# Last cross-attention of a four-layer block: where ScalarE copies the turned probabilities, and where TensorE turns the output

### What is the reference?

```python
def _L3_xattn_ref(x, cond, wq, bq, wkv, bkv, wp, bp):
    def _qdq(x):                      # int8 fake quantization along the last axis
        s = jnp.maximum(jnp.max(jnp.abs(x), axis=-1, keepdims=True) / 127.0, 1e-08)
        return jnp.clip(jnp.round(x / s), -127.0, 127.0) * s
    ...
    q = _qdq(x) @ _qdq(wq).T + bq     # 16 heads of 32
    kv = cond @ wkv.T + bkv
    ...
    attn = jax.nn.softmax(jnp.einsum('bnhd,bmhd->bhnm', q, k) * scale, axis=-1)
    o = jnp.einsum('bhnm,bmhd->bnhd', attn, v).reshape(B, N, C)
    return _qdq(o) @ _qdq(wp).T + bp
...
x = x + _L2_ffn_ref(_layernorm(x, axis=-1), L2_ffn_weight, L2_ffn_bias)
x = x + _L3_xattn_ref(_layernorm(x, axis=-1), ctx_2048, ...)
x = x + _L3_ffn_ref(_layernorm(x, axis=-1), L3_ffn_gate_cp, L3_ffn_up_cp, L3_ffn_down_cp)
```

### What was edited?

The list of steps is built anew. Within a pair the attention output is turned ("ot") after the product o and no longer between the scores and pT; TensorE and VectorE both follow. ScalarE gets a list of its own, `act_steps`, in which the copy of the odd turned probabilities (pT, two pairs earlier) stands ahead of the pair's two exponentials (s). No operation is added or removed.

```diff
--- before.py
+++ after.py
@@ -2289,15 +2289,15 @@
             NPAIR = NH // 2
 
 
-            steps = []
+            steps, act_steps = [], []
             for p in range(NPAIR):
-                steps.append(("s", p, 1))
-                if p == 3:
-                    steps.append(("ot", 0, 2))
-                steps.append(("pT", p - 2, 1) if p >= 2 else ("pT", NPAIR + p - 2, 2))
-                steps.append(("o", p - 3, 1) if p >= 3 else ("o", NPAIR + p - 3, 2))
-                steps += {1: [("norm", 0, 0)], 2: [("xi", 0, 0)], 3: [("xiT", 0, 0), ("oi", 0, 2)], 4: [("q", 0, 0)],
-                          5: [("oiT", 0, 2)], 6: [("qT", 0, 0), ("y", 0, 2)]}.get(p, [])
+                scores = ("s", p, 1)
+                turned = ("pT", p - 2, 1) if p >= 2 else ("pT", NPAIR + p - 2, 2)
+                rest = [("o", p - 3, 1) if p >= 3 else ("o", NPAIR + p - 3, 2)]
+                rest += {1: [("norm", 0, 0)], 2: [("xi", 0, 0)], 3: [("ot", 0, 2), ("xiT", 0, 0), ("oi", 0, 2)],
+                         4: [("q", 0, 0)], 5: [("oiT", 0, 2)], 6: [("qT", 0, 0), ("y", 0, 2)]}.get(p, [])
+                steps += [scores, turned] + rest
+                act_steps += [turned, scores] + rest
             even_order, odd_order, out_order = [], [], []
             for kind, j, lag in steps:
                 if kind == "pT":
@@ -2427,7 +2427,7 @@
 
             def act(act):
                 for i in range(NB + 2):
-                    for kind, j, lag in steps:
+                    for kind, j, lag in act_steps:
                         b = i - lag
                         if not 0 <= b < NB:
                             continue
```

### What did one profiled run look like?

The page is one execution under the profiler, slowest core; times in us unless marked ns, Lnnn a source line. Parts: engine busy times, 40 slices in busy tenths (PEclk is TensorE's granted clock), DMA queues, the critical chain, the costliest instruction groups (busy, mean ns, idle before and its releaser), DMA issues.

```text
span 2268.5 us, 28005 instructions
## 1 busy us (share of the span) xinstructions
PE 2112.2 (93%) x10300; PEld 1226.3 (54%) x10300; DVE 1119.7 (49%) x2457; ACT 840.2 (37%) x1741; POOL 180.8 (8%) x464
## 2 busy tenths in 40 slices
PE   8999999999999799999999999897788788888999
PEld 3555545555666344555555555565344355556665
DVE  1333455347121675555655556586365466664221
ACT  1233223321111354544545445454222245543331
POOL 0001010000000111110101100110100100000000
PEclk9999999999999999999999999998899899999999
DMA  5354443261631501200000001300103112110000
GB/s 226 132 195 182 172 157 138 119 242 48 197 125 47 226 24 43 97 27 21 21 21 27 22 21 33 136 18 15 32 20 129 50 53 76 63 61 11 11 11 14
DMA packets 60312, 185.08 MB, mean 82 GB/s; under 512 B 10578, under 2 KB 29010, under 8 KB 54463
## 3 DMA queue, kind: packets, MB, share of 16 engines
q1 hardware_dynamic: 58451, 145.55, 18.6%
q0 software_dynamic: 1728, 37.75, 4.3%
HBM read 124.61 MB, written 49.50 MB: 77 GB/s over the span
## 4 chain that ended last, share of the span: by engine, by line
PE 80%; DVE 11%; ACT 4%; issue 3%; DMA 1%; SPq 1%; POOL 0%; DVEq 0%; ACTq 0%; POOLq 0%
PE psum L120 57%; PE psum L113 8%; PE psum L1550 5%; PE psum L2605 4%; PE psum L1595 4%; DVE small L2484 2%; ACT WK L2442 1%; PE psum L1138 1%; DVE R L1305 1%; PE psum L2411 1%; DVE R L1304 1%; DMA R<-in_wkv 1%; DVE WK L319 1%; DVE small L296 0%; DVE WK L1295 0%
## 5 line engine op out<-in xcount | busy, mean ns | idle before, releaser
L120 PE MATMUL psum<-R,WK 128*125 128x512 f32 (+10 forms) x3158 | 1079.2, 488 | 28.9 <-DMA WK<-in_ctxT 7.5
L120 PEld LDWEIGHTS psum<-R,WK 128*112 128x112 f32 (+4 forms) x3158 | 514.4, 171 | 535.8 <-issue 418.0
L113 PE MATMUL psum<-small,WK 112*125 112x112 f32 (+5 forms) x2036 | 280.4, 267 | 93.6 <-ACT WK L2448 28.5
L113 PEld LDWEIGHTS psum<-small,WK 112*125 112x125 f32 (+5 forms) x2036 | 228.4, 155 | 185.4 <-issue 81.3
L120 PE MATMUL psum<-WK,R 128*32 128x128 f32 (+4 forms) x1880 | 260.6, 346 | 25.4 <-DMA WK<-d_cd 12.1
L120 PEld LDWEIGHTS psum<-WK,R 128*32 128x32 f32 (+3 forms) x1880 | 144.2, 135 | 120.8 <-issue 46.9
L1726 DVE TENSOR_REDUCE small<-psum 112x1 f32<-112x487 f32 x128 | 85.1, 665 | 194.2 <-PE psum L120 190.7
L120 PE MATMUL psum<-R 128*128 128x112 f32 (+3 forms) x832 | 126.1, 304 | 0.7 <-ACT R L937 0.7
L1550 PE MATMUL psum<-R,WK 128*112 128x512 f32 x256 | 120.1, 592 | 0.0
L1645 ACT ACTIVATE WK<-psum,small 112x487 f32<-112x487 f32 x128 | 96.9, 757 | 54.2 <-DVE small L1728 53.2
L2442 ACT ACTIVATE WK<-psum,small 112x375 f32<-112x375 f32 x128 | 72.2, 569 | 112.2 <-DVE small L2485 112.2
(11 more groups left out here) (235 smaller groups left out, 2154.4 us busy)
## 6 DMA issues: line engine op xcount, KB each, us to landing
R<-in_wf POOLq DMA_DIRECT2D x6, 4096.0 KB, 13.9
d_w<-R POOLq DMA_DIRECT2D x6, 2048.0 KB, 18.3
R<-d_w SPq DMA_DIRECT2D x6, 2048.0 KB, 10.2
WK<-in_ctxT SPq DMA_DIRECT2D x16, 750.0 KB, 5.8
d_v<-WK SPq DMA_DIRECT2D x16, 750.0 KB
R<-in_wq SPq DMA_DIRECT2D x7, 1024.0 KB, 7.4
R<-in_wo SPq DMA_DIRECT2D x6, 1024.0 KB, 15.0
d_k<-X SPq DMA_DIRECT2D x8, 750.0 KB, 3.2
```

The lines of the kernel that those rows point to most:

```text
L113: ins = pe.transpose(dst, src, idn[0:k, 0:k])
L120: ins = pe.matmul(dst, lhs, rhs, start=k == 0, stop=k == len(pairs) - 1)
```

### How fast was the old version?

| | |
|---|---|
| time, median of 3 runs | 2268.55 us (2267.19 to 2274.95) |
| profiled execution | 2270.31 us, its span in the trace 2268.5 us |
| granted TensorE clock over the span | 0.98 |
| TensorE busy | 2112.2 us (93%) |
| VectorE busy | 1119.7 us (49%) |
| ScalarE busy | 840.2 us (37%) |
| exponentials of the last attention (L2442) | 128 of 570 ns, the first at 1802.6 us, the last at 2047.2 us |

### What was predicted before the run?

The prediction took TensorE, idle on ScalarE's order, to bound the last attention: 7 x 5.31 = 37 us of waits at most, about a quarter kept, so 29 us off 2268.5 gives 2239 us; range 2229 to 2257, 8 times in 10.

### Did it help?

The kernel now needs 1.7% less time.

The kernel after takes 2231.36 us (median, 2228.9 to 2232.26) against 2268.26 us (2267.19 to 2274.95) for the kernel before in the same session: 36.9 us less, a ratio of 0.983 with a 95% interval of 0.9809 to 0.985.

What follows compares the result with a forecast made beforehand.

Steps and rivals of the forecast that it cites:

- What bounds the stage: Last attention: TensorE nearest its limit, busy 24.70 of 30 us; the rest is idle time, nearly all ended by ScalarE.
- The serial chain: On bank 5, scores, maximum, exponentials (1.22 us), copy (0.34) and next turning run one after another; the early copy breaks this.
- The strongest way to the other side: Exponentials wait behind the copy: up to 0.34 us for each of 64 pairs, 22 us, 2290 us; slower had chance 0.08.
- The later turning of the output: TensorE does pT and o while oT is copied; the wait before the turning was 1.32 us of the 5.31.
- the quarter that VectorE's long steps and oT were to keep: Output scaling, residual and the first o's wait for oT keep about a quarter of 37 us, leaving 29 us.
- 37 us of waits: TensorE's waits ended by ScalarE in the last attention: 5.31 us in 7 of 8 batches, 37 us at most.
- The prediction's reason why TensorE can go on: After the early copy TensorE goes on to the next scores, which need only the exponentials two pairs back; no separate size.

### Why was the prediction right?

The main cause of the 36.9 us is ScalarE's order in three of the eight pairs of a batch. There TensorE wanted bank 5 for xiT, oiT or qT, and the copy that empties it stood behind two exponentials which themselves waited for VectorE's maximum. With the copy early only in these three pairs (and the output turned later, which brought nothing by itself) the kernel took 2239.1 us against 2267.2, 28.1 us less. The length of a batch in the trace, read in the middle of the stage at a granted clock of 1.00, agrees; the two variants at 2238 and 2239 us cannot be told apart:

| what was changed | time, us | a batch, us |
|---|---|---|
| nothing (kernel before) | 2267.2 | 31.30 |
| the output turned later, ScalarE's old order | 2267.2 | 31.21 |
| turned later, copy early in the other five pairs | 2261.7 | 30.50 |
| turned later, copy early in the three pairs | 2239.1 | 27.41 |
| copy early in all pairs, output turned in its old place | 2238.4 | 27.61 |
| both in full (kernel after) | 2231.4 | 26.47 |

The last time comes from the session of the result, in which the kernel before took 2268.3 us.

- What bounds the stage. The prediction took TensorE's idle time to be what could be won, and ScalarE to be what ended it. From the first to the last exponential the stretch fell from 245.2 to 207.5 us, TensorE's idle time in it from 40.5 to 9.0 us. That was right. What is left is another matter: TensorE is now busy 29.28 of 30 us, and the chain of waits goes through VectorE more than through any other engine (45% of it in 30 us after), so a further gain would probably have to shorten the work of both. No run tried that.

- The serial chain. The prediction said that scores, maximum, exponentials, copy and the next turning go one after the other, and that the early copy breaks this. In the kernel after, TensorE starts oiT and qT without a wait, where it waited 1.69 and 1.56 us a batch. The Trainium skill's "PSUM — Partial Sum Buffer", section "Engine vs sequencer instructions", says that ScalarE's queue is a strict FIFO. The trace before agrees: ScalarE sat idle 2.27 us until 1913.09 us for the maximum, and made the copy of transposes that had ended at 1912.39 us (1911.58 + 0.81) only at 1914.20 us.

```profile
1911.58 0.81 PE L113 MATMUL psum<-small,WK 112*125 112x112 f32 x6
...
1913.09 0.57 ACT L2442 ACTIVATE WK<-psum,small 112x375 f32<-112x375 f32 x1 [2.27 <-DVE small L2485]
...
1914.20 0.43 ACT L2448 COPY WK<-psum 125x336 f32<-125x336 f32 x1
```

- The price of the new order. The strongest way to the other side was that exponentials behind the copy add 0.34 us to each of 64 pairs, 22 us, and with nothing won end at 2290 us. They did not, since the copy runs in time that ScalarE spent waiting for the maximum. On the chain after, it stands ahead of exponentials once a batch, with about 0.33 us (1872.75 to 1873.09 us). ScalarE's groups, 1800 to 2060 us (busy time and mean ns, then idle time before them), exponentials and copy before:

```profile
L2442 ACT ACTIVATE WK<-psum,small 112x375 f32<-112x375 f32 x128 | 72.2, 569 | 112.2 <-DVE small L2485 112.2
...
L2448 ACT COPY WK<-psum 125x336 f32<-125x336 f32 x64 | 27.9, 436 | 2.0 <-PE psum L113 2.0
```

and exponentials and copy after:

```profile
L2442 ACT ACTIVATE WK<-psum,small 112x375 f32<-112x375 f32 x128 | 72.3, 571 | 36.1 <-DVE small L2485 34.4
...
L2448 ACT COPY WK<-psum 125x336 f32<-125x336 f32 x64 | 28.3, 442 | 49.3 <-PE psum L113 49.3
```

The idle time before the copy grew from 2.0 to 49.3 us, that before the exponentials fell from 112.2 to 36.1 us; the sum fell by 29 us.

- The later turning of the output. The prediction counted its wait (1.32 us a batch) as one more gain. Alone it earned nothing that can be told from none (2267.2 us, as before): the wait moved to xiT behind it, for the copy out of bank 5 (28.5 us of such waits became 34.1). Beside the new order it is worth about 1.1 us a batch (27.61 us a batch without it, 26.47 with both; 2238.4 and 2231.4 us for the kernel): oT is waited for 0.34 us instead of 1.00, and VectorE empties bank 4 before it scales the output, where TensorE otherwise waits 0.45 us for it. So the two parts do not add up as separate waits would.

- The size. The mis-sized term is the quarter that VectorE's long steps and oT were to keep of 37 us of waits, which gave 29 us and 2239. A batch went from 31.30 to 26.47 us; of its 5.31 us of waits 0.71 us, or 13%, are left, and VectorE ends none of these. The other 0.23 us of the 4.83 us are TensorE's own busy time (25.99 to 25.76 us a batch), which the prediction did not count. Over the whole stretch it is the same: idle time fell by 31.5 us, near to the 29, and busy time by 6.2 us, in part with a higher granted clock (below). The prediction's reason why TensorE can go on, that scores need only the exponentials of two pairs earlier, agrees with the order of the steps; no run varied it. The measured 2231.4 us lies only 2 us above the lower end of the range.

### What carries over to other kernels?

When several engines walk one common list of steps, look for an engine that sits waiting while an instruction behind it in its queue is ready and empties a buffer another engine needs; give that engine its own order, and let the ready copy go first. Put it first where the next user of the shared bank comes right behind it: three of eight places, with the later turning, carried 28 of 37 us here. A wait seen at one place may only move to the next one that hangs on the same release, so sum waits by what releases them (here one copy), not by where they appear.

### What was not expected of the hardware?

TensorE's granted clock fell in the middle of this stage before the change, and not after it. Before, in stretches of 4 us (length; busy time and, in brackets, instructions of PE, PEld, DVE, ACT and POOL; granted clock; DMA share; GB/s), it is 0.50 from 1814 to 1818 us, the 1.2 GHz level throughout, and 0.67 from 2010 to 2014 us:

```profile
1814.00:1818.00 4.00, 4.00 (x21) 2.74 (x19) 1.52 (x3) 1.07 (x4) 0.00 (x0) 0.50 0.00 0
...
2010.00:2014.00 4.00, 3.30 (x21) 2.25 (x19) 1.52 (x3) 1.49 (x5) 0.00 (x0) 0.67 0.55 160
```

Between 1807 and 1813 us TensorE had been idle three times, 1.49, 0.62 and 1.33 us (its timeline), and the scores behind took 2.80 us; in the kernel after they took 1.47 us.

```profile
1808.84 0.55 PE L113 MATMUL psum<-small,WK 112*125 112x112 f32 x3 [1.49 <-DVE WK L2490]
1810.01 0.55 PE L113 MATMUL psum<-small,WK 112*125 112x112 f32 x3 [0.62 <-ACT WK L2448]
...
1812.60 0.53 PE L113 MATMUL psum<-small,WK 112*128 112x112 bf16 x4 [1.33 <-ACT WK L2448]
1812.92 2.80 PE L120 MATMUL psum<-WK,R 128*112 128x375 f32 x4
```

After, the clock is 1.00 (2.4 GHz) in 1814 to 1818 us:

```profile
1814.00:1818.00 4.00, 4.00 (x28) 2.75 (x27) 2.87 (x5) 1.73 (x7) 0.00 (x0) 1.00 0.00 0
```

Over the score batches the clock goes from 0.98 to 1.00, and with it comes part of the 6.2 us by which TensorE's busy time fell. Over the whole span the traces differ less, 0.980 and 0.982, since right behind the stage the clock fell in both kernels (0.78 from 2048 to 2064 us before, 0.64 from 2012 to 2026 us after).

The times of the single executions bound what the clock adds. With a mean granted clock of 0.982 the kernel before took 2264.9 to 2267.5 us (12 of 19 executions beside the experiments, median 2266.7), with 0.976 to 0.979 it took 2272.3 to 2275.7 us (the other 7). The kernel after took 2230.5 to 2232.3 us at 0.982 (3 executions, median 2232.2). At the same mean clock 34.4 of the 36.9 us thus remain, and by this estimate the clock makes up 2 or 3 us.

Why the clock fell is not shown. Waits alone do not say it: from 1900 to 1930 us before, TensorE had the same waits of up to 1.69 us, 5.31 us in all, and the clock stayed at 1.00. The Trainium skill's "TensorE: Matmul & The Clock Gate", in "Part 1: The HAM clock gate", says that TensorE is throttled by default and that activity releases it. The rows fit in part: at both ends of the stage the clock fell behind waits, but behind as long waits in its middle it held.
